# Feed-forward layers in another order of contraction tiles, batch endings at another place

### What does this kernel compute?

```python
def _tlin(x, w, s):
    return jnp.einsum('bsi,oi->bso', x, w) * s
h = jax.nn.silu(_tlin(x, w1_w, w1_s)) * _tlin(x, w2_w, w2_s)     # 256 -> 1024
h = jax.nn.gelu(_tlin(h, h1_w, h1_s), approximate=False)         # 1024 -> 1024
h = jax.nn.gelu(_tlin(h, h2_w, h2_s), approximate=False)         # 1024 -> 1024
return _tlin(h, w3_w, w3_s)                                      # 1024 -> 256
...
x = _layernorm(x + _L0_attn_ref(x, ...), axis=-1)
x = _layernorm(x + _L0_ffn_ref(x, ...), axis=-1)
```

### What was edited?

In h1 and h2 output tiles 0 and 1 first run over contraction tiles 0 to 5, then tile 0 over 6 and 7, tile 1 over 6 and 7, and the rest as before. In w3 token tiles 0 and 2 (different banks) run over contraction tiles 0 to 5 first. The ending of the batch before stands behind the tiles of layer h1 instead of between the gates. The last batch's ending runs in two halves of 256 tokens, with two roots and two stores.

```diff
+LATE = 2
...
-            store_chunk(BATCH - 1)
-            sp.wait_ge(stored, 16 * BATCH)
+            for half in range(2):
+                two = slice(2 * half, 2 * half + 2)
+                sp.wait_ge(f_ln_step, LN_STEPS * (BATCH - 1) + 12 + 2 * half)
+                sp.dma_start(out[BATCH - 1].rearrange("(i p) d -> p i d", p=P)[:, two, :], f_res[:, two, :]).then_inc(stored, 16)
+            sp.wait_ge(stored, 16 * BATCH + 16)
...
-            with pool.Fori(0, BATCH) as c:
+            with pool.Fori(0, BATCH - 1) as c:
                 norm_root(nc, pool, c, f_norm)
+            for half in range(2):
+                two = slice(2 * half, 2 * half + 2)
+                pool.wait_ge(f_ln_step, LN_STEPS * (BATCH - 1) + 5 * half + 5)
+                nc.gpsimd.tensor_tensor(f_rstd[:, two], f_var_eps[:, two], minus_half[:, two], ALU.pow).then_inc(f_root_made, 1)
...
+            def finish_last(c):
+
+                start = LN_STEPS * c
+                dve.wait_ge(stored, 16 * c)
+                dve.wait_ge(f_res_in, 16 * c + 16)
+                for half in range(2):
+                    two = slice(2 * half, 2 * half + 2)
+                    reach_alone(dve, f_out_ready, 2 * c + half + 1, dve_passed)
+                    nc.vector.tensor_tensor(f_res[:, two, :], f_out[half].rearrange("p (i d) -> p i d", i=2), s3[:],
+                                            ALU.mult).then_inc(f_out_scaled, 1)
+                    reach(dve, f_out_scaled, 2 * c + half + 1)
+                    nc.vector.tensor_tensor(f_res[:, two, :], f_res[:, two, :], x_res[:, two, :], ALU.add).then_inc(f_res_made, 1)
+                    reach_alone(dve, f_res_made, 2 * c + half + 1, dve_passed)
+                    for i in range(2 * half, 2 * half + 2):
+                        nc.vector.bn_stats(f_stats[:, i, :], f_res[:, i, :]).then_inc(f_ln_step, 1)
+                    reach_alone(dve, f_ln_step, start + 5 * half + 2, dve_passed)
+                    for i in range(2 * half, 2 * half + 2):
+                        nc.vector.bn_aggr(f_mv[:, i, :], f_stats[:, i, :]).then_inc(f_ln_step, 1)
+                    reach(dve, f_ln_step, start + 5 * half + 4)
+                    nc.vector.tensor_scalar(f_var_eps[:, two], f_mv[:, two, 1], LN_EPS, None, ALU.add).then_inc(f_ln_step, 1)
+                for half in range(2):
+                    reach_alone(dve, f_root_made, c + half + 1, dve_passed)
+                    for i in range(2 * half, 2 * half + 2):
+                        nc.vector.tensor_scalar(f_res[:, i, :], f_res[:, i, :], f_mv[:, i, 0:1], f_rstd[:, i:i + 1],
+                                                ALU.subtract, ALU.mult).then_inc(f_ln_step, 1)
...
             def chunk(c, done=None):
                 for m in range(FT):
                     gate(c, m)
                     if m > 0:
                         lo(c, m - 1, ha_hi, ha_lo)
-                    if done is not None:
-                        finish(done, m)
...
                         if done is None:
                             attention_tail(layer, m)
+                        elif layer == 1:
+                            finish(done, m)
...
-            for part in range(FT):
-                finish(BATCH - 1, part)
+            finish_last(BATCH - 1)
...
-                    for m in range(FT):
+
+                    def rows(m, kts):
                         n = FT * layer + m
-                        if n < F_RING:
-                            pe.wait_ge(gate_done, FT * c + FT - 1 + n // 2)
-                        else:
-                            pe.wait_ge(gelu_done, 2 * FT * c + n - F_RING + 1)
-                        for kt in range(FT):
+                        if 0 in kts:
+                            if n < F_RING:
+                                pe.wait_ge(gate_done, FT * c + FT - 1 + n // 2)
+                            else:
+                                pe.wait_ge(gelu_done, 2 * FT * c + n - F_RING + 1)
+                        for kt in kts:
...
+                    rows(0, range(FT - LATE))
+                    rows(1, range(FT - LATE))
+                    for m in range(FT):
+                        rows(m, range(FT - LATE if m < 2 else 0, FT))
...
-                for i in range(TI):
+
+                def tokens(i, kts):
                     tok = slice(P * i, P * i + P)
-                    for kt in range(FT):
+                    for kt in kts:
...
+                tokens(0, range(FT - LATE))
+                tokens(2, range(FT - LATE))
+                tokens(0, range(FT - LATE, FT))
+                tokens(1, range(FT))
+                tokens(2, range(FT - LATE, FT))
+                tokens(3, range(FT))
```

More of the change, by code:

```diff
@@ L1196, in chunk @@
                                       hi[:, kt, :], lo[:, kt, :], kt == 0, kt == FT - 1)
-                        mm.then_inc(f_ready, 1)
+                        if FT - 1 in kts:
+                            mm.then_inc(f_ready, 1)
+                    rows(0, range(FT - LATE))
+                    rows(1, range(FT - LATE))
+                    for m in range(FT):
+                        rows(m, range(FT - LATE if m < 2 else 0, FT))
                         if first:
@@ L1214, in chunk @@
                                   ha_hi[:, kt, tok], ha_lo[:, kt, tok], kt == 0, kt == FT - 1, weight_left=False)
-                    if i % 2:
+                    if i % 2 and FT - 1 in kts:
                         mm.then_inc(f_out_ready, 1)
+                tokens(0, range(FT - LATE))
[4 more added lines that the diff above has]
+                tokens(3, range(FT))
             def feed_forward(dt, readers):
```

### Where does the old version spend its time?

How to read it: one execution, slowest core, us unless ns; L and a number is a source line. 1 busy time by engine, 2 the same in 40 slices (tenths; PEclk the granted TensorE clock), 3 DMA queues, 4 the chain that set the end, 5 groups by cost and what they waited for, 6 DMA issues and landing times.

```text
span 1314.8 us, 23936 instructions
## 1 busy us (share of the span) xinstructions
PE 1193.9 (91%) x8214; PEld 810.9 (62%) x8214; DVE 733.0 (56%) x1229; ACT 657.7 (50%) x963; POOL 198.8 (15%) x235
## 2 busy tenths in 40 slices
PE   2888888888888899877999999999999999999996
PEld 1444444444444444434888787887878878878785
DVE  1466859697887878675645335244353263433523
ACT  3678878788887878765413214133241241321411
POOL 1333323333333333320000000000000000000000
PEclk9999989999999999987999999999999999999999
DMA  4355656657476655429300000000000000000000
GB/s 142 74 144 134 184 151 184 183 142 216 129 224 157 200 141 166 92 76 345 113 33 17 16 17 32 0 16 32 16 32 0 16 32 16 16 16 16 32 0 17
DMA packets 62527, 117.27 MB, mean 89 GB/s; under 512 B 8976, under 2 KB 14608, under 8 KB 62480
## 3 DMA queue, kind: packets, MB, share of 16 engines
q1 hardware_dynamic: 62480, 116.64, 31.3%
HBM read 46.35 MB, written 19.92 MB: 50 GB/s over the span
## 4 chain that ended last, share of the span: by engine, by line
issue 51%; PE 4%; DVE 2%; POOL 0%; DMA 0%; ACT 0%; POOLq 0%; DVEq 0%; SPq 0%; ACTq 0%
PE score_banks L1160 1%; DVE w_ring L786 1%; PE score_banks L1046 1%; PE acc_bank L1074 0%; PE misc_bank L1140 0%; PE misc_bank L1105 0%; PE misc_bank L1003 0%; DMA qc_stack<-qc_lo 0%; PE misc_bank L1038 0%; POOL f_rstd L1303 0%; DVE stats L1292 0%; DVE base_v L838 0%; DVE f_xt_lo L868 0%; DVE base_v L834 0%; POOL rstd L1303 0%
## 5 line engine op out<-in xcount | busy, mean ns | idle before, releaser
L661 ACT ACTIVATE f_h_full<-score_banks,f_scales 128x512 f32<-128x512 f32 x128 | 88.2, 689 | 358.5 <-PE score_banks L1160 358.4
L786 DVE TENSOR_TENSOR w_ring<-score_banks,keep 128x1024 int32<-128x1024 int32 (+1 forms) x192 | 191.6, 1040 | 31.6 <-PE score_banks L1046 31.5
L1160 PE MATMUL score_banks<-f_ha_hi,f_w_all 128*128 128x512 f32 x512 | 205.2, 401 | 2.9 <-DVE f_h_full L881 2.3
L1160 PE MATMUL score_banks<-f_hb_hi,f_w_all 128*128 128x512 f32 x512 | 203.2, 397 | 0.0
L1160 PE MATMUL score_banks<-f_hb_lo,f_w_all 128*128 128x512 f32 x512 | 201.7, 394 | 0.0
L1160 PE MATMUL score_banks<-f_ha_lo,f_w_all 128*128 128x512 f32 x512 | 201.4, 393 | 0.0
L592 ACT ACTIVATE w_ring<-w_ring 128x1024 f32<-128x1024 f32 (+1 forms) x192 | 176.3, 919 | 34.5 <-DVE w_ring L786 34.0
L585 ACT ACTIVATE e_ring<-score_banks 128x1024 f32<-128x1024 f32 (+1 forms) x192 | 158.1, 876 | 36.5 <-PE score_banks L1046 36.4
L777 DVE TENSOR_SCALAR e_ring<-e_ring 128x2048 f32<-128x2048 f32 (+1 forms) x96 | 101.0, 1052 | 113.6 <-ACT e_ring L585 113.5
L461 POOL TENSOR_SCALAR_AFFINE_SELECT e_ring<-e_ring 128x512 f32<-128x512 f32 (+1 forms) x96 | 78.8, 820 | 317.9 <-DVE e_ring L777 310.9
L1160 PEld LDWEIGHTS score_banks<-f_ha_hi,f_w_all 128*128 128x128 f32 x512 | 96.3, 188 | 34.4 <-DVE f_ha_lo L874 6.6
(11 more groups left out here) (123 smaller groups left out, 1792.5 us busy)
## 6 DMA issues: line engine op xcount, KB each, us to landing
piece<-in_wf SPq DMA_DIRECT2D x44, 256.0 KB, 2.9
wf_copy<-piece SPq DMA_DIRECT2D x44, 256.0 KB, 3.0
ky_stack<-ky_hi SPq DMA_DIRECT2D x64, 128.0 KB, 2.5
ky_stack<-ky_lo SPq DMA_DIRECT2D x64, 128.0 KB, 2.6
k_stack<-k_hi SPq DMA_DIRECT2D x64, 128.0 KB, 2.6
k_stack<-k_lo SPq DMA_DIRECT2D x64, 128.0 KB, 2.6
f_w_all<-wf_copy SPq DMA_DIRECT2D x2, 4096.0 KB, 25.7
f_x_turn<-x SPq DMA_DIRECT2D x9, 512.0 KB, 3.3
```

What stands on the lines that cost most here:

```text
L661: nc.scalar.activation(h_full[m % 2][:], f_bank[m % F_RING], ACT.Gelu, scale=scales[:, 1 + layer, m:m + 1]).then_inc(gelu_done, 1)
L786: nc.vector.tensor_tensor(w_ring[:, t % RING, 2 * i:2 * i + 2, 0:cols].bitcast(I32), pair_banks(w_pair(t, i), cols).bitcast(I32), keep[:, ...
L1160: mm = nc.tensor.matmul(out, left.bitcast(dt), right.bitcast(dt), start=first and n == 0, stop=last and n == 1)
```

### What were the times without the change?

| what | value |
|---|---|
| median of 3 runs | 1312.37 us (1307.35 to 1312.47) |
| profiled execution: its time, its span | 1316.58 us, 1314.8 us |
| TensorE busy (matmuls) | 1193.9 us, 91% |
| VectorE busy | 733.0 us, 56% |
| ScalarE busy | 657.7 us, 50% |
| GpSimd busy | 198.8 us, 15% |
| granted TensorE clock, mean of the span | 0.985 |
| root of batch 5's ending starts, root of batch 6's | 1147.46 us, 1233.02 us: 85.56 us apart |

### What was expected?

TensorE was taken as the limit in the feed-forward. The sum was 1312.4 - 4 (output layer) - 15 (ending moved) - 2 (end) = 1291; forecast 1291.5 us, between 1285 and 1300.

### Did it help?

The edit saved 1.6% of the run time.

The changed kernel takes 1290.95 us (median of four; 1286.89 us the fastest). The kernel before measured 1309.86 us beside it, the ratio is 0.9835 with a 95% interval of 0.981 to 0.986. Ratios here are estimated from the single runs and are not quotients of the medians, which would be 0.986 for this pair. Later, 15 runs of the kernel before gave a median of 1310.49 us. One of the four executions of the changed kernel ran at a granted clock of 0.85 and took 1359.51 us; it is left out of the ratio, and no trace shows where in it the clock was lower.

A forecast was written before the change was run, and what follows sets the result against it.

The forecast's parts named there:

- The main cause: Gated layer to h1: moving the previous batch's ending to h1 removes 2.1 us in seven batches, 15 us.
- The output layer: Before w3, first tokens wait 0.53 us for the last `f_ha_lo`; 24 matmuls ahead save 4 us over eight batches.
- The reorder in h1 and h2: Inside h1 and h2: worth nothing by itself; last contraction tile comes after 3.2 us, its preparation needs about 2.3 us.
- The end: After the last product: only half 1 runs behind it; parts shrink 0.65, 0.7, 0.7 us, VectorE loses 0.3; 2 us saved.
- The batch as a whole: Feed-forward batch: roots start 85.56 us apart, matmuls and transposes make 82.5 us, so about 3 us are waits.
- The way to slower that was named: Feed-forward: fewer pauses lower the granted clock; 4% less over 690 us costs 28 us, so 1319 us; slower 0.01.

### Why was the prediction right, and where its terms were off?

**The main cause.** The saving is TensorE's waiting, and about three quarters of it come from where VectorE does the previous batch's ending. With that ending alone moved out of the gates of w1/w2 and into layer h1, the feed-forward became 15.2 us shorter (period of a batch 85.49 to 83.30 us, time 1294.7 us, ratio 0.9897). The prediction gave this term 15 us. It had read it as two idle times of TensorE for gates (0.78 and 0.34 us, 0.94 and 0.50 us beyond the spacing) and a first h1 tile that came 0.7 us late: 2.1 us a batch, against 2.18 us measured. With only the order of w3 and the final halves changed, TensorE's 14 waits for gates stood as before (7.8 us in all).

**The output layer.** The prediction: the first token tile waits for the last lo part, 0.53 us a batch, and 24 matmuls put ahead of the late tiles cover it; 4 us. Measured with that order and the halves alone: 0.61 us in a period and 0.38 us in the first batch, 4.6 us in all if the last batch's w3 gains 0.6 us too. The term was mis-sized by about 0.6 us.

**The reorder in h1 and h2.** The prediction held it for worth nothing by itself, since the gate, its cast and its subtraction take 2.3 us and the last contraction tile is needed 3.2 us after the layer's start. This is the step that failed, in a small way: for h1 that reckoning left out the ending's work, behind which the last gate stands, though the term above had counted the same delay as 0.7 us. With the ending still between the gates the new order alone hides the late h1 tiles and takes 0.68 us off the period, 4.0 us of the feed-forward (ratio 0.9961). Beside the moved ending it is worth nothing in the period, as forecast: putting the old order back left it at 82.78 us. In the first batch it costs 0.54 us, which the prediction did not see: TensorE there waits 0.41 us for a copy that ScalarE does behind the first GELU. The change as a whole would have been 0.6 us better in the profile without it; the times cannot resolve this.

**Why the parts do not add.** The parts alone save 15.2 + 4.0 + 6.6 = 25.8 us, the whole change 20.7 us. The late first tile of h1 can be taken away by an earlier gate or by a later use, but only once: 7 batches of 0.68 us are 4.8 us, which is nearly all of the difference. The other two parts do add, almost: 15.2 + 6.6 = 21.8 us alone, and 21.3 us in the kernel that has both of them and the old order in h1 and h2.

**The end.** The prediction: only half the elementwise work runs behind the last product, 2 us saved (its own parts, 0.65 + 0.7 + 0.7 less 0.3 us, make 1.75). Measured from the last matmul's start to the end: 10.2 to 8.3 us, 2.0 us less. Inside the term sizes were off and cancelled, so that its closeness is in part luck. Half 0 held VectorE longer than the 0.3 us forecast: the scaling starts 0.39 us after the last matmul's start in the kernel before and 1.02 us in the changed one, so 0.6 us. The elementwise work behind it shrank by 1.8 us, not by 2.05 (scaling to root 4.15 to 2.99 us, normalisation 1.38 to 0.73 us). In return the store, forecast as unchanged, got shorter: a store of 256 KB landed 2.1 us after its issue where one of 512 KB took 2.8 us. The last root works on two columns instead of four and took 0.84 instead of 1.01 us, but this hardly counted: the normalisation starts 0.99 us after the root's start, where it was 1.04.

**The batch as a whole.** The prediction reckoned a batch without waits at 82.5 us (by its own spacings, 320 x 0.23 + 64 x 0.117 + 1, it is 82.1) and so about 3 us of waits. The changed kernel, in whose periods the trace shows no wait of TensorE, has one of 82.78 us, 2.7 us less than before.

**The total.** 4 + 15 + 2 = 21 us forecast, 20.7 us measured in the feed-forward of the two profiled executions. By the medians it is 18.9 us (1309.86 to 1290.95), and the interval of the ratio allows 18 to 25 us. The starting time of the sum was the median of three runs, 1312.37 us, 2 us above what more runs gave (1309.86 and 1310.49 us). That the forecast of 1291.5 us lies within 1 us of the measured 1290.95 us is therefore partly luck. The way to slower that was named, a falling clock in a denser feed-forward, did not happen in the profiled execution: the granted clock of the changed kernel is 1.00 from 700 to 1270 us, as it is in the kernel before from 700 to 1300 us.

### What carries over to other kernels?

When an engine that is 56% busy over the span feeds the engine that sets the pace, look at the stage with the shortest beat. Here a gate is due every 1.84 us (8 matmuls of 0.23 us) and a tile of h1 every 3.7 us, so the same 6 us of side work on VectorE cost 2.2 us a batch in one place and nothing in the other. Two cures for one wait do not add; before keeping both, take each away in turn, and look also at the one odd iteration (here the first batch) in which the second cure may delay something else. For a wait behind the last partial input of a chain, work on another output first, as long as a bank is free: in w3 this took away all 8 waits.

### What did the runs show of the hardware?

- The attention, whose code no kernel here changes, took between 609.3 and 619.7 us up to the first SiLU table load in the six profiles. The granted clock of TensorE in the first 200 us was 0.97 in the profile of the kernel before, the longest, and 0.99 in the shortest; but with the new order in h1 and h2 alone it was 0.95 there and the attention took 614.6 us, so this clock does not explain the scatter by itself. A comparison of whole spans carries this scatter of up to 10 us, while the batch period of the feed-forward at full clock repeats to 0.01 us between two kernels (82.78 and 82.78 us).
- A stream of matmuls of 512 columns, each with its own weight load, starts one every 0.227 us in the gated layer (14.54 us for 64) and every 0.233 us in h1 (29.86 us for 128) of the changed kernel's last batch, at a granted clock of 1.00, the 2.4 GHz level. The Trainium skill, "TensorE: Matmul & The Clock Gate", section "Back-to-back issue gap", gives about 131 ns for such a stream of weight loads and matmuls and about 216 ns as the isolated gap. The trace does not agree with the first and stays 11 to 17 ns above the second; the measurement decides here.
- Where its input is ready, the switch from SiLU to GELU costs ScalarE 1.30 us from the start of the table load to the first GELU (1136.83 to 1138.13 in the changed kernel). The Trainium skill, "ScalarE: Activation LUTs", section "What ACT_TABLE_LOAD costs", gives about 1283 ns for the load, with which the trace agrees (1.28 us), and about 2.66 us with a drain for every switch to a different set. There the trace differs: no such drain shows here, where the engine had been idle for 5.03 us before the load.
